# Layer 1's normalisation and attention three steps behind a tile's gathers in place of four

## What was changed

In layer 1 the number z, the step by which the normalisation follows a tile's gathers, is 3 in place of 4. Everything that is placed by z moves along: the projection from step 5 to 4 behind the tile's gathers, the scores from 6 to 5, the values and the add to x from 7 to 6, the moments of the result from 8 to 7, and the last step of the phase, T - 1 + z + 4, from 71 to 70. The gathers, the adds of the gathered rows, their moments and GpSimd's rstd keep their steps. Layer 0 is as it was.

```diff
@@ -216,7 +216,7 @@
-    z = 0 if layer == 0 else 4
+    z = 0 if layer == 0 else 3
     NORM = 7
     PICK, PLACE, SEND = 11, 13, 14
     NQ = T // 4
```

## The computation

```python
x = x + tanh(g_xattn[0]) * L0_attention(layernorm(x), ctx, ctx, mask, w_q, w_k, w_v, w_o)
x = x + tanh(g_ffn[0])   * L0_experts(layernorm(x), ...)     # shared + the sum of 6 of 64 experts, weighted
x = x + tanh(g_xattn[1]) * L1_attention(layernorm(x), ctx, Wq, bq, Wk, bk, Wv, bv)
x = x + tanh(g_ffn[1])   * L1_ffn(layernorm(x), w_gate, w_up, w_down)

def L1_attention(h, ctx, Wq, bq, Wk, bk, Wv, bv):            # 16 heads of 8
    q, k, v = heads(h @ Wq + bq), heads(ctx @ Wk + bk), heads(ctx @ Wv + bv)
    probs = softmax(einsum('bhqd,bhkd->bhqk', q, k) / sqrt(8))
    return merge_heads(einsum('bhqk,bhkd->bhqd', probs, v))
```

## The kernel as it stood

| what | value |
|---|---|
| time, median of 3 runs | 1764.48 us (1762.93 to 1764.91) |
| the profiled execution's own time | 1767.82 us |
| span of its profile | 1765.9 us |
| mean granted TensorE clock over the span | 0.86 of full speed |
| VectorE busy | 1394.5 us, 79% |
| TensorE (matmul) busy | 1382.7 us, 78% |
| GpSimd busy | 1114.2 us, 63% |
| ScalarE busy | 782.7 us, 44% |

### Its profile

One profiled execution on the slowest core, in us unless ns is written; L12 is line 12 of the kernel. 1 busy time (PEld: TensorE's weight loads), 2 busy tenths in 40 slices (PEclk: granted clock), 3 DMA queues, 4 the chain that ended last, 5 costly groups with the idle time before them and its releaser, 6 DMA issues. The chain is left out here.

```text
span 1765.9 us, 45940 instructions
## 1 busy us (share of the span) xinstructions
PE 1382.7 (78%) x11754; PEld 964.4 (55%) x11755; DVE 1394.5 (79%) x4523; ACT 782.7 (44%) x1901; POOL 1114.2 (63%) x1227
## 2 busy tenths in 40 slices
PE   3998888888871949999991687878778888577777
PEld 1655555555541547888880354555455555355555
DVE  5689888888865549888885688788788886799996
ACT  1555555455540214555550334444444444455553
POOL 2027777777776753444436777777777772577775
PEclk9999999899995969999995768777877778799998
DMA  5432222222211936777762222222222220000000
GB/s 180 115 131 69 64 67 68 64 67 65 68 53 45 234 101 188 216 218 217 217 195 69 64 65 64 64 62 64 65 62 64 65 62 14 0 18 18 18 16 26
DMA packets 218820, 155.53 MB, mean 88 GB/s; under 512 B 93954, under 2 KB 201860, under 8 KB 217860
## 3 DMA queue, kind: packets, MB, share of 16 engines
q0 software_dynamic: 31744, 65.08, 12.6%
q1 hardware_dynamic: 113268, 44.61, 9.4%
q10 hardware_dynamic: 73744, 45.09, 8.8%
HBM read 87.55 MB, written 67.11 MB: 88 GB/s over the span
## 5 line engine op out<-in xcount | busy, mean ns | idle before, releaser
L404 POOL DMA_INDIRECT rows<-rows_out,slot x384 | 370.5, 965 | 131.7 <-issue 125.0
L387 POOL DMA_INDIRECT rows_in<-to_send,slot x324 | 315.1, 973 | 96.4 <-issue 90.9
L484 PEld LDWEIGHTS pt_ps<-const_sb,probs 128*128 128x128 f32 x1024 | 118.2, 151 | 231.8 <-issue 224.8
L484 PE MATMUL pt_ps<-const_sb,probs 128*128 128x128 f32 x1024 | 179.8, 302 | 68.2 <-ACT probs_t L619 67.2
L1312 POOL DMA_DIRECT2D xin<-rows_in x224 | 122.8, 548 | 161.1 <-issue 150.4
L696 DVE SCALAR_TENSOR_TENSOR x_all<-rows,weights,x_all 128x128 f32 (+1 forms) x384 | 132.9, 346 | 74.9 <-DMA rows<-rows_out,slot 70.2
L649 ACT ACTIVATE probs<-score_ps 128x512 f32<-128x512 f32 x256 | 142.3, 595 | 111.5 <-PE score_ps L461 106.9
L913 DVE TENSOR_REDUCE neg_max<-score_ps 128x8 bf16<-128x512 f32 x256 | 169.2, 683 | 25.0 <-PE score_ps L451 23.4
L451 PE MATMUL score_ps<-k_sb,q_sb 64*64 64x512 f32 x1024 | 177.8, 773 | 0.0
L525 PE MATMUL b_ps<-v_sb,probs_t 128*64 128x18 f32 x4096 | 172.6, 219 | 6.0 <-ACT probs_t L639 0.2
L525 PEld LDWEIGHTS b_ps<-v_sb,probs_t 128*64 128x64 f32 x4096 | 148.1, 145 | 39.4 <-issue 23.9
(11 more groups left out here) (239 smaller groups left out, 3218.9 us busy)
## 6 DMA issues: line engine op xcount, KB each, us to landing
rows_out<-yout ACTq DMA_DIRECT2D x112, 256.0 KB, 2.7
cx<-in_ctx SPq DMA_DIRECT2D x256, 64.0 KB
xin<-rows_in SPq DMA_DIRECT2D x224, 64.0 KB, 2.0
xin<-rows_in POOLq DMA_DIRECT2D x224, 64.0 KB, 2.8
rows<-rows_out,slot POOLq DMA_INDIRECT x384
rows_in<-to_send,slot POOLq DMA_INDIRECT x324, 2.2
x_all<-in_x SPq DMA_DIRECT2D x4, 1024.0 KB, 9.8
rows_in<-zeros ACTq DMA_DIRECT2D x4, 1024.0 KB, 5.8
```

The lines of the kernel that those rows point to most:

```text
L387: pool.indirect_dma_start(M["rows_in"][:, :], bass.IndirectOffsetOnAxis(ap=slot[:, s.k % 4, j:j + 1], axis=0), to_send[:, s.k % 4, :], Non ...
L404: pool.indirect_dma_start(rows[:, s.k % 2, j, :], None, M["rows_out"][:, :], bass.IndirectOffsetOnAxis(ap=slot4[:, s.k % 4, j:j + 1], axis ...
L484: mm = pe.transpose(pt_ps[:, c, :], probs[:, (s.k - 1) % 2, (4 * r + c) * P:(4 * r + c + 1) * P], ident)
```

## Timing with the edit

The edit hardly moved the run time (-0.33%).

| | before | after |
|---|---|---|
| time, median of 8 runs each | 1763.89 us (1761.25 to 1767.25) | 1757.62 us (1755.50 to 1761.88) |
| ratio, with its 95% interval | | 0.9967 (0.9952 to 0.9981) |
| the same in us of before | | -5.8 (-8.5 to -3.4) |
| the profiled execution's own time | 1767.82 us | 1755.50 us |
| span of its profile | 1765.9 us | 1753.6 us |

The change makes the kernel faster by 0.33%.

The account below looks back on a forecast made before the run. The prediction took layer 1's time to be set where GpSimd's gathers and rstd meet the end of VectorE's step. 1764.5 - 5.8 (drain step) + 1 (leak) = 1759.7 us, range 1754 to 1767.

Parts of the forecast that it names:

- The price of the step: Layer 1's drain: one step fewer follows the last gather; a full-attention step takes 5.77 us, so 5.8 us is subtracted.
- The wait: Layer 1, every second step: VectorE's xn waits about 1.0 us for GpSimd's power; some 0.8 us reaches the first add.
- That the wait is absorbed: Layer 1's loop: nearly all of the wait vanishes in VectorE's idle time, 63.5 us in 49 waits for gathered rows.
- The leak: Layer 1's loop: 0 to 0.1 us leaks through in each of 31 pairs, about 1 us in all.
- The strongest other side: Layer 1's loop: VectorE lacks idle time in half the pairs, loses 12.8 us, ends at 1771.5 us; slower had chance 0.15.

## Afterwards

### Why the prediction was right, and where it was off

**The main cause, shown.** The kernel became faster by 5.8 us (ratio 0.9967, 0.9952 to 0.9981) because the pipeline of layer 1's attention runs one step less behind its last gather, in the drain. With the short drain and the new wait taken away the kernel still took 5.3 us less than before (ratio 0.9970, 0.9954 to 0.9987); with the wait put into the kernel before and its drain left long the time stayed (1.0004, 0.9991 to 1.0016); with one step more in place of one less the time rose by 4.1 us (1.0023, 1.0007 to 1.0039). In the traces the drain took 37.3 us with the change and 37.7 us with its wait taken away, against 47.0 us before (3.7 us of it in two slow steps, see below), 43.7 us with the wait alone and 51.3 us with one step more.

**The price of the step: right.** The prediction priced the missing step by two successive adds of VectorE in the drain, 1487.21 - 1481.44 = 5.77 us, in a stretch at the full granted clock (1.00 between 1480 and 1500 us). The measured gain is 5.8 us, and steps of 5.78 and 5.77 us stand in the drain of the kernel with one step more. That gain and price agree to a tenth of a microsecond is luck, as the gain's interval goes from 3.4 to 8.5 us. The two profiled executions alone would have misled: they differ by 12.3 us, of which 3.7 us lie in the drain's first two steps, where TensorE's granted clock was 0.50 between 1464 and 1474 us before and 0.94 after.

**The wait: there, and slightly mis-sized.** The prediction held that VectorE would wait 1.0 us for GpSimd's power in every second step; the trace has 32.0 us in 30 waits, 1.07 us each. It held that some 0.8 us of that would reach the first add behind it. In the one odd step compared, the wait was 1.12 us and the add moved by 0.95 us against the end of VectorE's step before (from 1.46 to 2.41 us), as the normalisation and the three small instructions behind it follow the wait one after another.

**That the wait is absorbed: right.** The prediction held that the wait would run out in time that VectorE idled anyway. What VectorE waits for changed, and the loop of the profiled execution did not get longer: 32.0 us of waiting for rstd came, 34.2 us of waiting for gathered rows and 7.4 us of waiting for TensorE went, and the 64 tiles' gathers took 520.7 us from first to last start, against 522.4 us. The loop runs at the pace of GpSimd's queue: twelve gathers at some 1.25 us from start to start and one power make up most of the 16.4 us from one power to the next (458.5 us in 28 such periods before, 456.7 us after), and its waits for the end of VectorE's step came to 15.1 us before and 11.5 us after, so that in these executions VectorE's new wait did not reach it. VectorE waits for rows because a gather's row in the trace ends well before its data are in: with the change the last gather of a tile ended at 1211.50, and VectorE's first add, released by the DMA, began at 1213.52, 2.0 us later. (The Trainium skill, "Perfetto Trace Analysis", section "DMA Instruction — SWDGE (GPSIMD)", says that the profile's end for such a transfer is the end of writing descriptors, not of moving data; this trace agrees, with those 2.0 us.) So the new wait and the wait for rows ran out side by side.

**The leak: not settled.** The prediction gave back 1 us, an estimate that no row shows, for pairs of steps without enough slack and so came to a gain of 4.8 us and a time of 1759.7 us; measured were 5.8 us and a median of 1757.62 us. The trace of after shows no loss in the loop, and the wait alone in the kernel before cost 0.7 us (-1.6 to +2.8). Whether it is 0 or 2 us these runs do not tell.

**The strongest other side: it did not come.** The strongest way to a slower kernel had half of the pairs of steps lose 0.8 us each, 12.8 us in all. For that VectorE would have had to be without idle time in its own loop of two steps; after the change it still waits 29.3 us for rows, and the wait alone cost at most 2.8 us by its interval.

### What to carry to other kernels

In a pipeline over tiles the number of steps between the first and the last stage is paid for once, at the end, with one step of the drain each; it is worth taking a stage forward as long as the wait that this puts into the loop runs out beside a wait that is already there. Read the price of the step from two successive drain steps at the full clock, and look for the slack in the engine's own row of waits for data, not in its busy share: VectorE, at 82% busy in this loop, took a wait of 1.07 us in every second step without a loss clear of the noise.

When the effect is a third of a per cent, two profiled executions are too few to size it: here they said 12.3 us where the runs said 5.8.

### What was not expected of the hardware

The granted clock of TensorE differs from one execution to the next. In the eight executions with the change its mean over the span went from 0.867 (1760.04 and 1761.88 us) to 0.885 (1755.50 us): the same kernel, 6 us apart, as much as the change is worth. That the clock made these 6 us is not shown: in the kernel before, a mean of 0.857 went with 1762.40 us and with 1770.61 us.

In the loop the traces show no gain from a higher clock: 0.75 and 0.83 of it went with 522.4 and 520.7 us of gathers, and 0.80, with the wait alone, with 527.1 us, which fits a loop whose pace GpSimd sets. In the drain, where VectorE waits for TensorE (2.08 us for b_ps at 1472.70 in the kernel before), two steps, the first at 0.50 of the clock and the second at 0.79, took 3.7 us longer than the same steps with the change, at 0.84 and 1.00.
